# Feed-forward of a token tile placed one tile behind attention instead of two, with the shifted row copied ahead

## The chip, the cores and the metric

The program runs on one Trainium2 chip, on all 8 of its cores. Each core computes one batch element of 512 tokens with 256 features; the cores exchange nothing. The metric is the time of one execution on the device, in microseconds (us), of the slowest core. The kernel before takes 458.95 us in the median of 3 runs (458.87 to 460.09).

## The reference

Two layers stand one after the other. Layer one adds to its input the sum of two branches that read the same normalised rows: a state-space scan, and a two-deep transformer with windowed attention. Layer two (gated linear attention and a routed feed-forward) is not touched by the change. Cut to what matters:

```python
xn = layernorm(x)                                  # 8 x 512 x 256
x = x + state_space(xn) + two_deep(xn)             # layer one
x = x + gated_attention(layernorm(x)) + routed_ffn(layernorm(x))   # layer two

def two_deep(x):
    for l in range(2):
        h = shift_token(x)                         # features 128..255 come from the token before
        q, k, v = split(h @ wqkv[l])               # l2norm and rotary on q, k
        x = x + local_attention(q, k, v) @ wo[l]   # a query sees its own 128 tokens and the 128 before
        h = shift_token(x)                         # again: half of each row is the row before
        h = layernorm(h) * lg[l] + lb[l]
        a, g = split(h @ w1[l] + b1[l])            # 2 x 682 hidden features
        x = x + (a * gelu(g)) @ w2[l] + b2[l]
    return x

def state_space(x):                                # 512 channels, 16 states each
    h_n[t] = exp(-(n + 1) * dt[t]) * h_n[t - 1] + B_n[t] * xa[t]
    y[t] = sum_n h_n[t] * C_n[t]
    return (y * silu(z)) @ out_w + out_b
```

The second `shift_token` is the one that the change is about: the feed-forward of a token needs the attention result of the token before it, so token 0 of a 128-token tile needs the last row of the tile before.

## The kernel before

The transformer branch works on tiles of 128 tokens: 4 tiles in each of 2 depths, 8 in all, in the order of the list `ATT`. They are called tile 0 to tile 7 here; tile g is `(l, t) = (g // 4, g % 4)`. The program is written out by hand for each engine: TensorE (`pe`), ScalarE (`act`), VectorE (`dve`), GpSimd (`pool`) and the DMA queue of SyncE (`sp`). Each runs its own list in order and waits on semaphores. Nothing reorders them, so the place of a call in the source is its place in the engine's queue.

In its iteration g TensorE does, in this order: scores of tile g; the query product of tile g+1; four pairs of transposed probabilities ("pT"), with the value and key products of tile g+1 between them; then the hidden products of the feed-forward of an older tile (`ffn_hidden`, 24 products that the hardware runs as 48); the transposed softmax sums; `attend`; the second feed-forward product of the older tile (`ffn_down`); the transposes of the next tile's query and key; the transposes of the normalised rows for the next feed-forward (`ffn_in`, called nT in the table of banks); and `attend_out` (key "wo"). The function `behind(g)` names the older tile: `ATT[g - 2]`. So hidden and down in iteration g are those of tile g-2, while the shifted rows of tile g-1 are normalised and transposed in iteration g, for use in iteration g+1.

The rows of a feed-forward come about like this. VectorE adds the product "wo" of tile g into `xf`. SyncE then copies the tile from `xf` to `xs`, shifted by one token in the upper half of the features, by three transfers that each add 16 to `shifted[l][t]`: the lower half, rows 0 to 126 of the upper half, and one row that comes from the tile before. In the next iteration VectorE waits for all 48, takes mean and variance (`norm_starts`, lines 1072 to 1077), ScalarE makes the inverse deviation, and VectorE writes the normalised rows (`norm_ends`, line 1081, a tensor_scalar of 128x256 from `xs` to `xs`). TensorE transposes them, ScalarE scales them into `nT` (`ffn_features`), and TensorE makes the hidden products, ScalarE their Gelu (with two loads of its function table around them), VectorE the gate product (`hidden`, line 1306). `ffn_down` must be added into `xf` only when the last row of `xf` has been read.

The state-space branch runs beside it, cut into 32 half steps. Each has two scans on VectorE (line 1144, 128x512), one product with the row C on VectorE (`weigh_states`, 128x1024), and on GpSimd one input product (line 1395) and one sum (line 1410), each of 128x1024. Four half steps (A to D) go with each tile, and three are left for a tail. GpSimd also makes the two scalings of query and key (lines 1380 and 1385).

Products of the transformer branch rotate over four PSUM banks in the order that `block_products()` lists; a product waits until the product four before it has been read out. After tile 7 a tail makes what is left: hidden and down of tile 6, then rows, hidden and down of tile 7, and the output product of the state-space branch. Layer two follows, some 174 us of nearly uninterrupted TensorE.

## Time and profile before

| | |
|---|---|
| time, median of 3 runs | 458.95 us (458.87 to 460.09) |
| the profiled execution: time, span of its slowest core | 460.5 us, 458.7 us (core 3) |
| spans of all cores | 450.8 to 458.7 us |
| TensorE busy | 410.5 us, 90% of the span |
| VectorE, ScalarE, GpSimd busy | 302.2, 259.6, 243.8 us |
| chain that ended last | 71% on TensorE, 13% on VectorE, 5% on ScalarE, 4% DMA |

The profile shows core 3, the slowest. The prediction's sum is a difference against this execution; the median of the runs is 1.5 us below its 460.5 us, and its span 1.8 us below. Per stage of core 3: tile 1's iteration takes 28.4 us, tiles 2 to 7 between 25.3 and 26.2 us each, the tail with the start of layer two about 30 us.

In a timeline a row gives start, duration, engine, line, operation, output and inputs, and in square brackets the idle time just before it and what ended that. Several equal instructions in a row are merged; the duration is then that of all of them.

### The profile page before, as it was taken

The page shows a single profiled execution, that of the slowest core. Times are in us where ns is not written, and L with a number is a line of the kernel's source. Part 1 is how long each engine was busy: PE and PEld are TensorE (multiplying, and loading weights), DVE is VectorE, ACT ScalarE, POOL GpSimd, SP SyncE. Part 2 cuts the span into 40 slices and gives each one's busy share as a digit, 9 for nine tenths or more (in the row PEclk, how much of TensorE's full clock was granted, in tenths as well). Part 3 has the DMA queues.
Part 4 walks back from the last instruction along what each step waited for, and adds up shares of the span by engine and source line. Part 5 has one row for each costly group of instructions (what it writes and reads, how often), then busy time and mean ns, then how long its engine had stood idle before and what let it go on. Part 6 is the DMA issues. An engine that isn't in the chain of part 4 may idle for free.

```text
span 458.7 us, 6553 instructions; the slowest of 8 cores (450.8 to 458.7 us)
## 1 busy us (share of the span) xinstructions
PE 410.5 (90%) x2334; PEld 273.2 (60%) x2334; DVE 302.2 (66%) x509; ACT 259.6 (57%) x592; POOL 243.8 (53%) x140
## 2 busy tenths in 40 slices
PE   1699969579999889999996969998999999999997
PEld 1344426266858576776875867445454445877785
DVE  4392568889899999989969897720678105633321
ACT  2358666548777785868757657434387452352122
POOL 0094038297798999879798965126312004312420
PEclk9999799889999999999997989999999999999999
DMA  6878712001014101103238253000000000000000
GB/s 144 211 171 220 219 45 81 23 7 53 3 34 150 35 25 34 25 8 83 12 125 279 88 175 94 1 0 1 0 1 1 0 0 1 0 1 13 13 1 23
DMA packets 29350, 27.53 MB, mean 60 GB/s; under 512 B 14359, under 2 KB 24166, under 8 KB 29318
## 3 DMA queue, kind: packets, MB, share of 16 engines
q1 hardware_dynamic: 29318, 27.11, 20.5%
q8 instruction: 19, 0.31, 0.3%
q14 instruction: 13, 0.11, 0.1%
HBM read 25.50 MB, written 0.56 MB: 57 GB/s over the span
## 4 chain that ended last, share of the span: by engine, by line
PE 71%; DVE 13%; ACT 5%; DMA 4%; issue 3%; POOL 2%; SPq 1%; DVEq 0%; ACTq 0%; POOLq 0%
PE ps L1699 35%; PE ps L545 30%; DVE one_st L1144 4%; DMA one_xs<-one_xf 3%; PE ps L554 3%; PE ps L664 1%; DVE one_scratch L1066 1%; DMA one_xs<-in_L_attn_x 1%; DVE one_qk L1066 1%; DVE one_ssq L1207 1%; PE ps L1707 1%; ACT one_dt L799 1%; DVE one_xs L1081 1%; DVE one_nmax L1222 1%; ACT one_sm L799 1%
## 5 line engine op out<-in xcount | busy, mean ns | idle before, releaser
L1395 POOL TENSOR_TENSOR one_st<-one_brow,one_xa 128x1024 f32<-128x1024 f32 x32 | 75.4, 2362 | 6.1 <-DMA one_brow<-rows_b 2.1
L1144 DVE TENSOR_TENSOR_SCAN one_st<-ps,one_st 128x512 f32<-128x512 f32 x64 | 74.4, 1205 | 0.0
L1410 POOL TENSOR_TENSOR one_y<-one_y,one_st 128x1024 f32<-128x1024 f32 x29 | 68.5, 2362 | 5.2 <-DVE one_st L1066 5.2
L545 PE MATMUL ps<-one_wqkv,one_hT 128*128 128x512 f32 x96 | 47.7, 624 | 2.3 <-ACT one_sm L799 2.3
L545 PEld LDWEIGHTS ps<-one_hid,one_w 128*128 128x128 f32 (+1 forms) x384 | 44.7, 185 | 4.6 <-issue 2.2
L545 PE MATMUL ps<-one_hid,one_w 128*128 128x128 f32 (+1 forms) x384 | 46.6, 281 | 0.9 <-ACT one_hid L799 0.9
L799 ACT ACTIVATE ps<-one_dt 128x512 f32<-128x512 f32 x64 | 36.5, 603 | 3.9 <-DVE one_st L1144 3.9
L1380 POOL TENSOR_TENSOR one_qk<-one_qk,one_scratch 128x1024 f32<-128x1024 f32 x8 | 18.9, 2358 | 36.5 <-DVE one_scratch L1066 36.5
L799 ACT ACTIVATE one_sm<-ps,one_nmax 128x256 f32<-128x256 f32 (+1 forms) x64 | 27.7, 456 | 15.6 <-DVE one_nmax L1222 15.6
L181 ACT ACT_TABLE_LOAD x26 | 33.4, 1283 | 5.3 <-PE ps L1699 3.9
L1066 DVE TENSOR_TENSOR one_st<-one_st,ps 128x1024 f32<-128x1024 f32 x29 | 35.1, 1210 | 0.2
L2142 POOL TENSOR_TENSOR two_vt<-two_v,two_decay_k 128x1024 f32<-128x1024 f32 x3 | 6.6, 2205 | 47.1 <-PE ps L1699 29.8
L2142 POOL TENSOR_TENSOR two_ogg<-two_og,two_gate 128x512 f32<-128x512 f32 x8 | 10.2, 1277 | 39.5 <-DVE two_og L1986 39.5
L545 PEld LDWEIGHTS ps<-one_wqkv,one_hT 128*128 128x128 f32 x96 | 17.8, 199 | 17.8 <-issue 14.1
L545 PE MATMUL ps<-one_w,one_hid 128*128 128x256 f32 (+2 forms) x96 | 25.2, 405 | 0.5 <-DVE one_hid L1306 0.5
L664 PEld LDWEIGHTS ps<-one_ident,one_sm 128*128 128x128 f32 x112 | 12.5, 141 | 18.4 <-DVE one_scratch L1066 12.8
L664 PE MATMUL ps<-one_ident,one_sm 128*128 128x128 f32 x112 | 15.8, 278 | 8.0 <-DVE one_scratch L1066 7.0
L1222 DVE TENSOR_REDUCE one_nmax<-ps 128x2 f32<-128x512 f32 (+1 forms) x32 | 18.4, 618 | 5.5 <-PE ps L545 5.3
L545 PEld LDWEIGHTS ps<-one_w,one_hid 128*128 128x128 f32 (+2 forms) x96 | 17.5, 196 | 6.5 <-issue 3.7
L1385 POOL TENSOR_TENSOR one_qk<-one_qk,one_rnorm 128x1024 f32<-128x1024 f32 x8 | 15.2, 1902 | 10.5 <-ACT one_rnorm L799 10.3
L545 PE MATMUL ps<-one_hid,one_vv 128*64 128x128 f32 x224 | 15.7, 297 | 4.9 <-DVE one_hid L1306 4.9
L545 PEld LDWEIGHTS ps<-one_kT,one_qT 64*128 64x128 f32 x224 | 14.6, 197 | 6.3 <-issue 6.3
(220 smaller groups left out, 876.1 us busy)
## 6 DMA issues: line engine op xcount, KB each, us to landing
one_brow<-rows_b SPq DMA_DIRECT2D x16, 256.0 KB, 3.5
one_wqkv<-in_L_ffn_wqkv SPq DMA_DIRECT2D x2, 1536.0 KB, 9.3
one_w<-in_L_ffn_w SPq DMA_DIRECT2D x2, 1364.0 KB
one_w<-in_L_ffn_w SPq DMA_DIRECT2D x2, 640.0 KB
one_in_w<-in_L_attn_in_w SPq DMA_DIRECT2D x1, 1024.0 KB, 7.7
one_wo<-in_L_ffn_wo SPq DMA_DIRECT2D x2, 512.0 KB, 9.3
two_wq<-in_L_attn_Wq SPq DMA_DIRECT2D x1, 1024.0 KB, 6.7
two_w1t<-in_W_turned SPq DMA_DIRECT2D x1, 1024.0 KB, 15.3
```

Of the source, the lines that this page charges most:

```text
L181: self.nc.scalar.preload_act_table_set(self.now)
L545: return pe.matmul(out, lhsT, rhs, start=first, stop=last)
L664: last = pe.transpose(bank[:, h, k, :], sm[:, p, h, k * P:(k + 1) * P], ident)
L799: return nc.scalar.activation(out, src, func, **kw)
L1066: return nc.vector.tensor_tensor(out, a, b, op)
L1144: nc.vector.tensor_tensor_scan(s, decay[:, i % 2, :], s, 0.0, ALU.mult, ALU.add).then_inc(scanned, 1)
L1222: nc.vector.tensor_reduce(nmax[:, p, :], bank[:, :, lo:], AX, ALU.max, negate=True)\
L1380: nc.gpsimd.tensor_tensor(qk[:], qk[:], sq[:], ALU.add).then_inc(rotated, 1)
L1395: nc.gpsimd.tensor_tensor(st[:, slot:slot + 2, :], row, xa[:, 2 * half:2 * half + 2, :], ALU.mult)\
L1410: nc.gpsimd.tensor_tensor(rows, rows, st[:, slot:slot + 2, :], ALU.add).then_inc(y_added, 1)
L1699: return pe.matmul(out, lhsT, rhs, start=first, stop=last)
L2142: return nc.gpsimd.tensor_tensor(out, a, b, op)
```

## The change

`behind(g)` becomes `ATT[g - 1]`: iteration g makes the whole feed-forward of tile g-1, whose rows are normalised in the same iteration. So `ffn_in` and `ffn_features` move from the end of the iteration to just ahead of `ffn_hidden`, and VectorE's `norm_ends` from behind the gate products to just behind the scans of half step B. Tile 1's iteration gets a feed-forward (of tile 0) that it did not have; the tail keeps only that of tile 7. The third transfer, one row for the tile after, is now issued an iteration earlier, since the add of `ffn_down` would otherwise overwrite the row that it reads; `add_down` waits for it. The order of the PSUM banks follows. In the tail the two additions of x move ahead, and `stage_two_rates` stands between mean and normalising.

```diff
 def behind(g):
-    return ATT[g - 2] if g >= 2 else None
+    return ATT[g - 1] if g else None
...
-        out += hidden(*behind(g)) if behind(g) else []
+        out += [(("nT",) + behind(g), "act")] + hidden(*behind(g)) if g else []
         out += [(("rb", l, t), "act"), (("oT", l, t), "dve")]
         out += [(("down",) + behind(g), "dve")] if behind(g) else []
         out += [(("qT",) + ahead, "act"), (("kT",) + ahead, "act")] if ahead else []
-        out += [(("nT",) + ATT[g - 1], "act")] if g else []
...
# SyncE
+                if t == 0:
+                    sp.dma_start(xs[0:1, t, P:H], zero_row).then_inc(shifted[l][t], 16)
                 sp.dma_start(xs[:, t, 0:P], xf[:, t, 0:P]).then_inc(shifted[l][t], 16)
                 sp.dma_start(xs[1:P, t, P:H], xf[0:P - 1, t, P:H]).then_inc(shifted[l][t], 16)
-                before = xf[P - 1:P, t - 1, P:H] if t else zero_row
-                sp.dma_start(xs[0:1, t, P:H], before).then_inc(shifted[l][t], 16)
+                if t + 1 < NT:
+                    sp.dma_start(xs[0:1, t + 1, P:H], xf[P - 1:P, t, P:H]).then_inc(shifted[l][t + 1], 16)
...
# TensorE
             if behind(g):
+                ffn_in(*behind(g))
                 ffn_hidden(*behind(g))
...
-            if g:
-                ffn_in(*ATT[g - 1])
             attend_out(l, t)
             ssm_row((l, t, "D"))
-        ffn_hidden(1, 2)
         ssm_row(("tail", 0))
-        ffn_down(1, 2)
         ffn_in(1, 3)
...
# ScalarE
             take(3)
+            if g:
+                ffn_features(*ATT[g - 1])
             widen_sums(g)
...
-            if g:
-                ffn_features(*ATT[g - 1])
-            else:
+            if g == 0:
                 write_decays(0)
...
-        ffn_gates(1, 2)
-        tables.hold(ACT.Exp)
...
# VectorE
             scans((l, t, "B"))
+            if g:
+                norm_ends(*ATT[g - 1])
             if ahead:
                 rotate(*ahead, 1)
                 least_squares(*ahead)
             scans((l, t, "C"))
+            weigh_states((l, t, "B"))
             if behind(g):
                 for b in range(HIDDEN_BANKS):
                     hidden(*behind(g), b)
             if g == 0:
                 mean_rows()
-            if g:
-                norm_ends(*ATT[g - 1])
-            weigh_states((l, t, "B"))
...
-                add_rows(("down",) + behind(g), behind(g)[1])
+                add_down(*behind(g))
...
+        def add_down(l, t):
+
+            if t + 1 < NT:
+                dve.wait_ge(shifted[l][t + 1], 16)
+            add_rows(("down", l, t), t)
...
-        for b in range(HIDDEN_BANKS):
-            hidden(1, 2, b)
+        last_gates()
         norm_starts(1, 3)
-        last_gates()
+        stage_two_rates()
         norm_ends(1, 3)
         half_row(("tail", 1))
-        stage_two_rates()
-        add_rows(("down", 1, 2), 2)
...
# GpSimd
         add_x(0, slice(0, 2), ("down", 1, 1))
+        add_x(1, slice(2, 3), ("down", 1, 2))
         rows(("tail", 0))
...
-        add_x(1, slice(2, 3), ("down", 1, 2))
         add_x(2, slice(3, 4), ("wo", 1, 3))
```

TensorE in iteration 6, before, from the key product of tile 7 (the first row) over the hidden products of tile 4 to attend_out of tile 6; `one_hid` with `one_w_1_59` are the hidden products, with `one_w_1_61` that of `ffn_down`:

```order
L545 MATMUL ps<-one_wqkv_55,one_hT 128x512 x2
L545 MATMUL ps<-one_hid,one_w_1_59 128x128 x20
L545 MATMUL ps<-one_hid,one_w_1_59 42x128 x4
L545 MATMUL ps<-one_bc_94,one_pick_95 128x512
L672 MATMUL ps<-one_ident,one_turned 128x128 x4
L545 MATMUL ps<-one_hid,one_vv 64x128 x16
L545 MATMUL ps<-one_w_1_61,one_hid 128x256 x6
L554 MATMUL ps<-one_ident,one_qk 128x128 x8
L554 MATMUL ps<-one_ident,one_xs 128x128 x2
L545 MATMUL ps<-one_wo_57,one_oT 128x256 x4
```

The same place in the changed kernel, where the hidden products are those of tile 5:

```order
L546 MATMUL ps<-one_wqkv_55,one_hT 128x512 x2
L555 MATMUL ps<-one_ident,one_xs 128x128 x2
L546 MATMUL ps<-one_hid,one_w_1_59 128x128 x20
L546 MATMUL ps<-one_hid,one_w_1_59 42x128 x4
L546 MATMUL ps<-one_bc_94,one_pick_95 128x512
L673 MATMUL ps<-one_ident,one_turned 128x128 x4
L546 MATMUL ps<-one_hid,one_vv 64x128 x16
L546 MATMUL ps<-one_w_1_61,one_hid 128x256 x6
L555 MATMUL ps<-one_ident,one_qk 128x128 x8
L546 MATMUL ps<-one_wo_57,one_oT 128x256 x4
```

The two transposes of `one_xs` moved from ahead of the product with `one_wo` to ahead of the hidden products, which now use what these transposes bring.

VectorE in the same iteration, before, from the rows' statistics to the second of the two products with the row C; line 1081 is `norm_ends`, line 1306 the gate products:

```order
L1072 BN_STATS one_stat<-one_xs 128x6
L1075 BN_AGGR one_mv<-one_stat 128x2
L1077 TENSOR_SCALAR one_var<-one_mv 128x1
L1144 SCALAR_TENSOR_TENSOR one_st<-ps,one_st 128x512 x2
L1066 TENSOR_TENSOR one_qk<-ps,one_rope 128x512
L1207 TENSOR_REDUCE one_ssq<-one_scratch 128x8
L1066 TENSOR_TENSOR one_scratch<-ps,one_rope 128x512
L1212 TENSOR_SCALAR one_ssq<-one_ssq 128x16
L1144 SCALAR_TENSOR_TENSOR one_st<-ps,one_st 128x512 x2
L1306 SCALAR_TENSOR_TENSOR one_hid<-ps,one_col,one_in_w 128x128 x5
L1306 SCALAR_TENSOR_TENSOR one_hid<-ps,one_col,one_in_w 42x128
L1081 TENSOR_SCALAR one_xs<-one_xs,one_mv,one_rstd 128x256
```

The same place in the changed kernel, where line 1077 is now `norm_ends`:

```order
L1068 BN_STATS one_stat<-one_xs 128x6
L1071 BN_AGGR one_mv<-one_stat 128x2
L1073 TENSOR_SCALAR one_var<-one_mv 128x1
L1140 SCALAR_TENSOR_TENSOR one_st<-ps,one_st 128x512 x2
L1077 TENSOR_SCALAR one_xs<-one_xs,one_mv,one_rstd 128x256
L1062 TENSOR_TENSOR one_qk<-ps,one_rope 128x512
L1203 TENSOR_REDUCE one_ssq<-one_scratch 128x8
L1062 TENSOR_TENSOR one_scratch<-ps,one_rope 128x512
L1208 TENSOR_SCALAR one_ssq<-one_ssq 128x16
L1140 SCALAR_TENSOR_TENSOR one_st<-ps,one_st 128x512 x2
L1062 TENSOR_TENSOR one_st<-one_st,ps 128x1024
```

`norm_ends` moved up by five rows and the gate products' places; everything ahead of it stands where it stood. The product with the row C of half step B moved ahead of the gate products.

## Rows read from the trace of the kernel before

**Rows 1.** The page: busy time of TensorE, and the chain that ended last.

```profile
PE 410.5 (90%) x2334; PEld 273.2 (60%) x2334; DVE 302.2 (66%) x509; ACT 259.6 (57%) x592; POOL 243.8 (53%) x140
PE 71%; DVE 13%; ACT 5%; DMA 4%; issue 3%; POOL 2%; SPq 1%; DVEq 0%; ACTq 0%; POOLq 0%
```

**Rows 2.** Timeline of TensorE, iteration 6: scores, hidden products, C row, next scores.

```profile
203.36 0.59 PE L545 MATMUL ps<-one_window,one_ident_bf 128*128 128x512 bf16 x2
...
214.91 5.63 PE L545 MATMUL ps<-one_hid,one_w 128*128 128x128 f32 x48
220.47 0.39 PE L545 MATMUL ps<-one_bc,one_pick 80*128 80x512 bf16 x1
...
229.03 0.59 PE L545 MATMUL ps<-one_window,one_ident_bf 128*128 128x512 bf16 x2
```

**Rows 3.** Timeline of VectorE, the same iteration: last score maxima, scans B, norm_ends.

```profile
206.71 1.29 DVE L1222 TENSOR_REDUCE one_nmax<-ps 128x2 f32<-128x512 f32 x2 [0.34 <-PE ps L545]
...
214.00 2.34 DVE L1144 TENSOR_TENSOR_SCAN one_st<-ps,one_st 128x512 f32<-128x512 f32 x2
...
222.17 0.40 DVE L1081 TENSOR_SCALAR one_xs<-one_xs,one_mv,one_rstd 128x256 f32<-128x256 f32 x1
```

**Rows 4.** Timelines of TensorE and ScalarE in the tail: transposes, nT, hidden products.

```profile
268.39 0.44 PE L554 MATMUL ps<-one_ident,one_xs 128*128 128x128 f32 x2 [2.57 <-DVE one_xs L1081]
269.73 7.17 PE L545 MATMUL ps<-one_hid,one_w 128*128 128x128 f32 x48 [0.90 <-ACT one_hid L799]
268.87 0.81 ACT L799 ACTIVATE one_hid<-ps,one_col 128x128 f32<-128x128 f32 x2 [3.45 <-PE ps L554]
```

**Rows 5.** Timelines of VectorE and GpSimd, two places where they meet.

```profile
170.60 1.63 DVE L1081 TENSOR_SCALAR one_xs<-one_xs,one_mv,one_rstd 128x256 f32<-128x256 f32 x1
265.96 2.38 DVE L1081 TENSOR_SCALAR one_xs<-one_xs,one_mv,one_rstd 128x256 f32<-128x256 f32 x1
170.18 1.90 POOL L1385 TENSOR_TENSOR one_qk<-one_qk,one_rnorm 128x1024 f32<-128x1024 f32 x1 [0.99 <-ACT one_rnorm L799]
266.02 2.17 POOL L1425 TENSOR_TENSOR one_y<-one_y,one_xb 128x1024 f32<-128x1024 f32 x1
```

**Rows 6.** Timeline of GpSimd: first, seventh and eighth product after scaling tile 7.

```profile
224.97 2.36 POOL L1410 TENSOR_TENSOR one_y<-one_y,one_st 128x1024 f32<-128x1024 f32 x1
...
239.42 2.34 POOL L1410 TENSOR_TENSOR one_y<-one_y,one_st 128x1024 f32<-128x1024 f32 x1
241.91 2.35 POOL L1395 TENSOR_TENSOR one_st<-one_brow,one_xa 128x1024 f32<-128x1024 f32 x1
```

**Rows 7.** TensorE after an idle stretch; a window's busy times, then clock granted, DMA.

```profile
69.06 1.09 PE L554 MATMUL ps<-one_ident,one_qk 128*128 128x128 f32 x8 [2.00 <-POOL one_qk L1385]
270.00:271.00 1.00, 1.00 (x6) 1.00 (x7) 0.90 (x2) 0.55 (x2) 0.00 (x0) 0.50 0.40 135
```

**Rows 8.** Timeline of TensorE, iteration 1: end of the key product, next scores.

```profile
88.54 0.38 PE L545 MATMUL ps<-one_bc,one_pick 80*128 80x512 bf16 x1
...
100.12 0.59 PE L545 MATMUL ps<-one_window,one_ident_bf 128*128 128x512 bf16 x2
```

**Rows 9.** Timelines of TensorE and VectorE, iteration 4: first score, scans B.

```profile
152.17 0.38 PE L545 MATMUL ps<-one_window,one_ident_bf 128*128 128x256 bf16 x2
161.51 2.34 DVE L1144 TENSOR_TENSOR_SCAN one_st<-ps,one_st 128x512 f32<-128x512 f32 x2
```

**Rows 10.** Timelines of TensorE, VectorE and the SyncE queue, iteration 7.

```profile
235.87 5.70 PE L545 MATMUL ps<-one_hid,one_w 128*128 128x128 f32 x48
246.88 3.68 PE L545 MATMUL ps<-one_hid,one_vv 128*64 128x128 f32 x32 [3.27 <-DVE one_hid L1306]
...
254.62 1.89 PE L545 MATMUL ps<-one_wo,one_oT 128*128 128x256 f32 x8
240.45 0.43 DVE L1072 BATCH_NORM_STATS2 one_stat<-one_xs 128x6 f32<-128x256 f32 x1 [3.22 <-DMA one_xs<-one_xf]
231.96 5.21 SPq L530 DMA_DIRECT2D one_xs<-one_xf  x1
```

More of the change, by code:

```diff
@@ L256, in block_products @@
         out += [(("qT",) + ahead, "act"), (("kT",) + ahead, "act")] if ahead else []
[L257 removed]
         out += [(("wo", l, t), "dve")]
[L259 removed]
+    out += [(("nT", 1, 3), "act")] + hidden(1, 3) + [(("out", 1), "dve"), (("down", 1, 3), "dve")]
     return out
```

1 line of the change is left out of this document (removed).

## The prediction

> **What bounds the kernel now.** I read the chain of waits first: 71% of what sets the end is TensorE [rows 1]. So a microsecond in which TensorE has to wait is a microsecond of the kernel, and other engines' time counts only where TensorE comes to wait for it. Then the timelines of one iteration. In iteration 6 TensorE starts the scores at 203.36 and the next scores at 229.03, 25.67 us later; the hidden products start at 214.91, right behind the key product, and the next thing (the row C) at 220.47, so they take 5.56 us and 8.56 us follow up to the next scores [rows 2]. VectorE in the same iteration has its last idle time (0.34 us) ahead of the last two maxima at 206.71, then works without a gap up to the scans of half step B, which run from 214.00 to 216.34 [rows 3]. It is bound by its own list, and that list starts from the scores of this iteration. That is the point on which all hangs: before, what TensorE needs for the hidden products was made one iteration earlier.
>
> **The wait inside an iteration.** Now the normalised rows of the same iteration are needed. Up to the scans B nothing moved on VectorE, so `norm_ends` can start at 216.34, which is 12.98 us after the scores. It takes 0.40 us [rows 3]. From the transposes to the hidden products the path over ScalarE takes 269.73 - 268.39 = 1.34 us [rows 4]. Hidden products: 216.34 + 0.40 + 1.34 = 218.08 instead of 214.91, 3.17 us later, and TensorE has nothing else in its queue: the C row, the sums and `attend` stand behind. The two transposes leave the end of the iteration; eight of the kind take 1.09 us [rows 7], so two give back 0.27. Net 2.9 us for each of iterations 2, 3, 5 and 6: 11.6 us. What is late next? VectorE, ScalarE and GpSimd get 2.9 us of slack each, and the 8.56 us behind the hidden products stay TensorE's own.
>
> Iteration 4 is the first of a depth, with half the score and `attend` work. Its scans B end at 163.85, 11.68 us after its scores [rows 9]; 11.68 + 0.40 + 1.34 + 5.56 = 18.98; behind it 8.56 less 0.27 and less half of an `attend` (32 products at the low clock take 3.68 us [rows 10], at the high one about half that, 16 about 0.9) = 7.4. That is 26.4 against its 25.3: +1.1 us. Iteration 1 had no feed-forward. Its key product ends at 88.54, and the next scores start at 100.12 [rows 8]. Hidden products at 88.54 + 1.34 and 0.6 behind other ScalarE work = 90.5, to 96.1, then 8.3 to 104.4: +4.3 us, because its own waits of the second half are filled with the 8.6 us of new work. Together 17.0 us.
>
> **The shared lock.** `norm_ends` took 0.40 us where GpSimd was idle [rows 3], but 1.63 and 2.38 us where it met a GpSimd product, and it ended 0.15 us behind that product both times (172.23 against 172.08, 268.34 against 268.19) [rows 5]. It waits until GpSimd's instruction is over. Before, it stood in the hole in which GpSimd waits for the inverse norms. Now it comes at 12.98 us after the scores. GpSimd's list hangs on the hidden products' end: first product 224.97 - 220.47 = 4.50 us after it, the seventh over at 21.29, the eighth from 21.44 to 23.79 [rows 2, 6]. `norm_ends` comes 8.56 - 0.27 + 12.98 = 21.27 us after it, and where the rows of depth 1 are transposed ahead of the scores (iterations 3, 5, 6) 0.27 later, 21.54: 0.1 us after the eighth product has begun. The wait is then 2.25 us; had it come 0.1 us earlier, nothing. Ends 0 and 2.35 us each; I take 1.6, the mean of the two measured (1.23 and 1.98): 4.8 us. In iteration 4 it comes 1.3 us earlier, at 20.24, inside the seventh product: 1.05 us. In iteration 2 GpSimd has seven products instead of eight, and I take nothing. Together 5.9 us.
>
> **The clock.** A longer hole on TensorE costs more than itself. After 2.57 us without work (and 0.90 more behind the transposes) the granted clock was 0.50, 1.2 GHz, from 270 to 271 [rows 4, 7], and the 48 hidden products took 7.17 instead of 5.63 us: 1.54 more [rows 2, 4]. After 3.27 us idle `attend` took 3.68 us [rows 10]. After 2.00 us idle eight transposes took 1.09 us, the high clock [rows 7]. The new holes: 1.8 us ahead of the transposes and 0.9 behind in iteration 2, where I take half, 0.75; 3.4 and more in iterations 3 to 6: 4 x 1.55 = 6.2. Together 7.0 us, between 0 and 5 x 1.8.
>
> **Iteration 7 and the tail.** Here VectorE waited 3.22 us for the third of the transfers [rows 10], whose issue alone took 5.21 us behind a load from memory. That copy is issued an iteration earlier now; I take the wait as gone. VectorE is there at 240.45 - 3.22 = 237.23; statistics 0.8, scans 2.3: `norm_ends` at 240.3. GpSimd's seventh product ends at 241.76 + 0.27 = 242.03 [rows 6]; hidden products at 242.03 + 0.4 + 1.34 = 243.8, against 235.87 [rows 10]; 5.6 and 1.5 for the clock: 250.9; and 5.6 (8.56 without the transposes of query and key and without `attend_out`) to `attend_out` at 256.5, against 254.62: +1.9 us. Ends: -1.4 with neither lock nor clock, +5.1 if the transfers are still 3.2 late. The tail loses hidden and down of tile 6, but they stood beside the transfers of tile 7 and their normalising: TensorE waits at 268.39 for `norm_ends`, which lost 1.98 us to GpSimd [rows 4, 5]. With the sooner transfers and GpSimd's additions moved ahead this wait may go, so I take -1.9 us, between +0.5 and -3. The added semaphore wait of `add_down` costs nothing: its row was copied some 20 us before; queued behind it are the scans D, which are not late.
>
> **Sum.** 17.0 + 5.9 + 7.0 + 1.9 - 1.9 = 29.9 us. Against the profiled execution 460.5 + 29.9 = 490.4; the median of the runs is 1.5 below that, 488.8 us.
>
> **Rivals.**
> The lock in full. In each of iterations 3, 5 and 6 GpSimd wins and `norm_ends` pays 2.25 us instead of 1.6, in iteration 2 as well, and the clock falls in all five: +1.95 + 2.25 + 0.8 = 5.0 more, 494 us. For it: the 0.1 us above, and that the slowest of eight cores counts. Against: the start of a product is only known to some tenths. The Trainium skill, in SBUF — State Buffer, section "SBUF: two separate sides", calls the pair an exclusive lock held for the whole instruction, and "the other fully blocks": by that rule a `norm_ends` 0.1 us too late pays the whole product, which is this rival; the two rows agree with it.
>
> Light holes. `norm_ends` slips in between two products and the holes of 3 us leave the clock alone in most iterations: 17.0 - 1.4 - 2.3 + 0 to 7 for what falls nevertheless, 472 to 480 us, middle 477. For it: the 0.15 us between products is just where it comes. Against: both holes above 2.5 us in the rows were followed by the low clock.
>
> Faster, by the tail. The feed-forward of tile 6 leaves the tail and TensorE has only to follow: -8.6 us (5.6 + 3.0), in iteration 7 the wait for the transfer (3.2) and half of its 3.68 us go, -5.0; iteration 1 costs 4.3: -9.3, 449.7 us. This decides as soon as the rows of an iteration are normalised by the time its key product ends, 3.2 us earlier than I find. Against: VectorE has no gap between 206.71 and 216.34 that could close [rows 3], and the tail waits for transfers, not for TensorE.
>
> The change does what it says only if the transfers of a tile land within 9 us, before the statistics. They did in all iterations but the seventh. If two more are late by 3 us, that is +6 on top, 495 us.
>
> **Chances.** The sum, 482 to 492 us: 0.50. Lock in full or transfers late, 492 to 500: 0.20. Light holes, 470 to 482: 0.24. Faster by the tail: 0.04; within 0.3% by a mixture: 0.02. The likeliest is the sum, 488.8 us. The range leaves out the faster case, the lower end of the light holes and the end beyond 497: 473 to 497. A change of under 0.3% (1.4 us) can't be told from none here; faster 0.04, same 0.02, slower 0.94.
>
> **What would show it.** In the timeline of TensorE in iterations 2 to 6 a wait for the normalised rows ahead of the two transposes of `one_xs`, 1.8 us or more, and one of 0.9 behind them; iterations of 28.5 to 32 us instead of 25.7. Durations of line 1077 above 0.4 us, each ending with a GpSimd product. Granted clock 0.50 inside the hidden products, and these taking 7 us. In iteration 7 no wait for a transfer on VectorE. The tail from `attend_out` to the hidden products of tile 7 about 13 us instead of 15.1. If TensorE shows no wait there, and the iterations keep 26 us, the prediction is wrong from its first term on; if the waits are 1.8 us and the clock stays, the light case is right.

## The result, and the profile after

The changed kernel takes 499.6 us (median of 4 runs, 499.3 to 529.9), the kernel before 458.9 us (457.8 to 460.1) beside it on the same chip: a ratio of 1.0885, 95% interval 1.0851 to 1.0919, that is 40.7 us more. Forecast were 488.8 us, 29.9 more, with a range up to 497. The direction and the mechanism of the iterations were right; 10.8 us were missed, 9.3 of them behind the last iteration. (In some executions the granted clock of a pair of cores, a die or a whole chip is lower for a stretch, so times are those of the other, undisturbed executions, or of undisturbed cores where the text says so.)

The page of the profile after (span 497.9 us, core 5; the lines answer to [rows 1]):

```profile
PE 424.1 (85%) x2334; PEld 284.2 (57%) x2334; DVE 306.0 (61%) x509; ACT 261.9 (53%) x592; POOL 242.3 (49%) x140
PE   1999886897979879798693925799999999999997
PEclk9998888998999989999797877699999999999999
PE 71%; DVE 11%; ACT 7%; issue 5%; POOL 4%; DMA 1%; DVEq 0%; POOLq 0%; ACTq 0%
```

The span has grown by 39.2 us, TensorE's busy time only by 13.6 with the same 2334 products: two thirds of the loss is TensorE standing still, the rest are products at the lower clock. From about 236 us on the clock row shows 7 tenths four times and 6 once; before, one 7 and one 8 stand there.

TensorE's timeline, iteration 6 (start, duration, engine, line, operation, [idle time before it <- releaser]). It answers to [rows 2]:

```profile
224.20 0.59 PE L546 MATMUL ps<-one_window,one_ident_bf 128*128 128x512 bf16 x2
...
234.03 1.88 PE L546 MATMUL ps<-one_wqkv,one_hT 128*128 128x512 f32 x4
239.66 0.44 PE L555 MATMUL ps<-one_ident,one_xs 128*128 128x128 f32 x2 [3.75 <-DVE one_xs L1077]
241.00 8.65 PE L546 MATMUL ps<-one_hid,one_w 128*128 128x128 f32 x48 [0.90 <-ACT one_hid L797]
...
257.88 0.59 PE L546 MATMUL ps<-one_window,one_ident_bf 128*128 128x512 bf16 x2
```

The iteration takes 33.7 us instead of 25.7. Behind the key product there is a hole of 3.75 us for the normalised rows, one of 0.90 us for ScalarE, and the same 48 hidden products take 8.65 instead of 5.63 us [rows 2]. VectorE's normalising (line 1077) in iterations 2 and 4 to 6, and GpSimd beside the last of them:

```profile
115.95 0.39 DVE L1077 TENSOR_SCALAR one_xs<-one_xs,one_mv,one_rstd 128x256 f32<-128x256 f32 x1
...
175.47 1.32 DVE L1077 TENSOR_SCALAR one_xs<-one_xs,one_mv,one_rstd 128x256 f32<-128x256 f32 x1
206.01 0.92 DVE L1077 TENSOR_SCALAR one_xs<-one_xs,one_mv,one_rstd 128x256 f32<-128x256 f32 x1
237.10 2.50 DVE L1077 TENSOR_SCALAR one_xs<-one_xs,one_mv,one_rstd 128x256 f32<-128x256 f32 x1
...
237.12 2.34 POOL L1394 TENSOR_TENSOR one_st<-one_brow,one_xa 128x1024 f32<-128x1024 f32 x1
```

The operation that takes 0.39 us alone took 2.50 us when it met GpSimd's product: it ended at 239.60, GpSimd at 239.46. Its row even starts 0.02 us ahead of GpSimd's, and on all eight cores of this execution VectorE's row starts 0.02 to 0.06 us ahead in this iteration and takes 2.50 to 2.55 us. Iterations 2 to 7 one by one, from the rows of this core: holes 1.62, 1.62, 3.00, 2.15, 3.75, 6.21 us; line 1077 0.39, 0.39, 1.32, 0.92, 2.50, 2.00 us; hidden products 7.21, 7.36, 7.36, 7.33, 8.65, 8.21 us.

The tail, from the `wo` product of the last tile on, first two rows of the kernel before (output products and the first transposes of layer two), then the changed kernel:

```profile
276.83 7.17 PE L545 MATMUL ps<-one_out_w,one_y 128*128 128x256 f32 x32
284.82 0.41 PE L1707 MATMUL ps<-one_ident,two_xn 128*128 128x128 f32 x2 [0.82 <-DVE two_xn L2005]
...
286.43 1.99 PE L546 MATMUL ps<-one_wo,one_oT 128*128 128x256 f32 x8
292.37 0.49 SPq L484 DMA_DIRECT2D two_wo<-in_L_attn_Wo  x1
292.90 5.29 SPq L538 DMA_DIRECT2D one_xs<-in_L_attn_x  x2
296.67 0.41 DVE L1077 TENSOR_SCALAR one_xs<-one_xs,one_mv,one_rstd 128x256 f32<-128x256 f32 x1 [0.34 <-ACT one_rstd L797]
298.72 7.17 PE L546 MATMUL ps<-one_hid,one_w 128*128 128x128 f32 x48 [0.90 <-ACT one_hid L797]
302.96 0.72 POOL L1430 TENSOR_TENSOR one_xf<-one_xf,one_xs 128x256 f32<-128x256 f32 x1 [8.60 <-DMA one_xs<-in_L_attn_x]
303.64 3.33 POOL L1409 TENSOR_TENSOR one_y<-one_y,one_st 128x1024 f32<-128x1024 f32 x1
307.05 2.17 POOL L1424 TENSOR_TENSOR one_y<-one_y,one_xb 128x1024 f32<-128x1024 f32 x1
...
311.60 3.09 POOL L1424 TENSOR_TENSOR one_y<-one_y,one_xb 128x512 f32<-128x512 f32 x2
313.34 9.86 PE L546 MATMUL ps<-one_out_w,one_y 128*128 128x256 f32 x32 [7.45 <-POOL one_y L1424]
324.02 0.41 PE L1706 MATMUL ps<-one_ident,two_xn 128*128 128x128 f32 x2 [0.82 <-DVE two_xn L2004]
```

Here stands what the prediction did not see. The addition of x for tile 2 was put ahead of the last sums and gates on GpSimd, and GpSimd takes its list in order. x is loaded behind 2.5 MB of weights (line 538; `two_wo` is the last part of them), issued at 292.90, so GpSimd waits 8.60 us, the sums and gates queue up behind it, and TensorE waits 7.45 us for them in front of the output products, which then run at the low clock (9.86 us). From `wo` to the output products it is 26.91 us; before it was 22.21, from 254.62 [rows 10] to 276.83. To the first transposes of layer two it is 37.6 instead of 30.2 us.

### The profile page after: what moved, and what is told of

It reads as the page before. It is cut to its first block, busy times and chain, and to the rows that moved or that the text cites. A ratio compares the mean times of both kernels' runs of the same rounds, so it can differ in the third digit from the quotient of the medians.

```text
span 497.9 us, 6559 instructions; the slowest of 8 cores (493.0 to 497.9 us)
## 1 busy us (share of the span) xinstructions
PE 424.1 (85%) x2334; PEld 284.2 (57%) x2334; DVE 306.0 (61%) x509; ACT 261.9 (53%) x592; POOL 242.3 (49%) x140
## 4 chain that ended last, share of the span: by engine, by line
PE 71%; DVE 11%; ACT 7%; issue 5%; POOL 4%; DMA 1%; DVEq 0%; POOLq 0%; ACTq 0%
PE ps L546 33%; PE ps L1698 32%; DVE one_st L1140 4%; PE ps L555 3%; DVE one_xs L1077 2%; POOL one_y L1409 2%; PE ps L665 1%; ACT one_scratch L797 1%; PE ps L1706 1%; DVE one_scratch L1062 1%; ACT one_hid L797 1%; DVE one_nmax L1218 1%; DVE one_ssq L1203 1%; DVE one_qk L1062 1%; ACT one_dt L797 1%
## 5 line engine op out<-in xcount | busy, mean ns | idle before, releaser
L546 PE MATMUL ps<-one_hid,one_w 128*128 128x128 f32 (+1 forms) x384 | 59.0, 326 | 7.9 <-ACT one_hid L797 5.4
L546 PEld LDWEIGHTS ps<-one_hid,one_w 128*128 128x128 f32 (+1 forms) x384 | 56.0, 227 | 11.1 <-ACT one_hid L797 7.1
L555 PE MATMUL ps<-one_ident,one_xs 128*128 128x128 f32 x24 | 6.0, 367 | 34.7 <-DVE one_xs L1077 34.7
L1384 POOL TENSOR_TENSOR one_qk<-one_qk,one_rnorm 128x1024 f32<-128x1024 f32 x8 | 15.2, 1902 | 40.4 <-ACT one_rnorm L797 40.2
L546 PEld LDWEIGHTS ps<-one_wqkv,one_hT 128*128 128x128 f32 x96 | 18.0, 201 | 17.9 <-issue 14.3
L797 ACT ACTIVATE one_in_w<-ps,one_col 128x128 f32<-128x128 f32 (+1 forms) x48 | 14.8, 363 | 23.9 <-PE ps L546 23.9
L555 PEld LDWEIGHTS ps<-one_ident,one_xs 128*128 128x128 f32 x24 | 3.4, 179 | 40.7 <-DVE one_xs L1077 32.9
L1308 DVE SCALAR_TENSOR_TENSOR one_hid<-ps,one_col,one_in_w 128x128 f32<-128x128 f32 (+1 forms) x48 | 14.2, 342 | 17.0 <-ACT one_in_w L797 14.9
L665 PEld LDWEIGHTS ps<-one_ident,one_sm 128*128 128x128 f32 x112 | 12.9, 145 | 18.9 <-DVE one_scratch L1062 12.7
## 6 DMA issues: line engine op xcount, KB each, us to landing
two_w1t<-in_W_turned SPq DMA_DIRECT2D x1, 1024.0 KB, 15.2
```

The costliest lines, as they stand in the source:

```text
L546: return pe.matmul(out, lhsT, rhs, start=first, stop=last)
L555: last = pe.transpose(bank[:, i * P:(i + 1) * P], source(i), ident)
L665: last = pe.transpose(bank[:, h, k, :], sm[:, p, h, k * P:(k + 1) * P], ident)
L797: return nc.scalar.activation(out, src, func, **kw)
```

## The experiments

Theories: (1) the tail is GpSimd's queue; (2) in the iterations three things add up: the place of the normalising in VectorE's list, the lock between VectorE and GpSimd, and TensorE's clock; (3) iteration 7 lost its wait for the transfers because a row is copied ahead. The rival to (1) is that VectorE makes the gates late, to (2) that the slow products stand beside other work, to (3) that something else in the queue made the copies late.

### The tail: the addition put back, and its load put ahead

```
-        add_x(1, slice(2, 3), ("down", 1, 2))
         rows(("tail", 0))
...
         gates(slice(c, c + 1), HALVES - 3, gated_ready)
+        add_x(1, slice(2, 3), ("down", 1, 2))
```

> The changed kernel (499.6 us) with one edit undone: GpSimd's addition of x for tile 2 stands behind the gates again. Theory 'queue of GpSimd': the 7.45 us for which TensorE waits at the last output product is the gates standing behind an addition that waits 8.60 us for its x; with the addition behind them the wait shrinks to some tenths and the output product also keeps the high clock (9.86 to about 7.2 us): 489.5 to 492.5 us. Rival 'VectorE': the gates are late because the last states are late, the addition only fills a gap: 497 to 500 us, with TensorE still waiting 5 us or more in front of the same product.

> The changed kernel with one edit undone: GpSimd's addition of x for tile 2 stands behind the gates again. Theory 'queue of GpSimd': 5 to 9 us below the changed kernel of the same group, no wait in front of the output products (7.17 instead of 9.86 us), but a longer one in front of the last two transposes of normalised rows, since these lose to the gates now. Rival 'VectorE': within 2 us of the changed kernel.

The second run of this kernel had the changed kernel itself beside it as a base:

> The changed kernel as it is, on the same chip and beside the same runs of the kernel before as the three others of this group: a base for them. Every theory expects 8 to 9.5% above before, and TensorE's wait of 7 to 8 us for GpSimd in front of the output products.

Measured in that group: before 458.8, changed 499.9 (ratio 1.0887, 1.0838 to 1.0936; TensorE's wait in front of the output products 7.25 us), addition put back 492.7 us (1.0731, 1.0682 to 1.0780), so 7.3 us less, as expected. Of the first run (508.3 to 546.2 us) only the timeline of the tail can be read, and it is the same: 22.05 us from `wo` to the output products. The tail of the second run:

```profile
287.23 1.99 PE L546 MATMUL ps<-one_wo,one_oT 128*128 128x256 f32 x8
297.55 2.36 DVE L1077 TENSOR_SCALAR one_xs<-one_xs,one_mv,one_rstd 128x256 f32<-128x256 f32 x1
297.59 2.17 POOL L1424 TENSOR_TENSOR one_y<-one_y,one_xb 128x1024 f32<-128x1024 f32 x1
301.55 7.83 PE L546 MATMUL ps<-one_hid,one_w 128*128 128x128 f32 x48 [0.90 <-ACT one_hid L797]
309.31 7.17 PE L546 MATMUL ps<-one_out_w,one_y 128*128 128x256 f32 x32
317.31 0.41 PE L1706 MATMUL ps<-one_ident,two_xn 128*128 128x128 f32 x2 [0.83 <-DVE two_xn L2004]
```

No wait in front of the output products, 7.17 us at the high clock, and 22.08 us from `wo` to them. One part of the gain is given back at once: GpSimd, no longer blocked, runs its gates beside the normalising, which takes 2.36 instead of 0.41 us; the hidden products start 14.3 us behind `wo` instead of 12.3 and take 7.83 us. To layer two it is then 30.1 us, as long as in the kernel before.

> The changed kernel with the addition left where the change put it, but the load of x for tile 2 issued by SyncE in iteration 7, before the copies of tile 7 and the 2.5 MB of weights, and no longer behind them. If only the order on GpSimd matters (an instruction in front of the gates that waits for a late transfer), this too brings 489.5 to 493 us: the wait of 8.60 us in front of the addition is gone, and the addition itself costs 0.7 us. Rival 'load on GpSimd': the place itself costs, whatever the transfer does: above 495 us. A second rival: SyncE's queue now blocks the copies of tile 7 (it waits for the transposes of tile 6 first): then 'wo' to the hidden products of tile 7 grows from 12.3 us.

```
                     sp.dma_start(xs[:, 0:2], x_rows[0][:, 0:2]).then_inc(x_again[0], 16)
+                    FB.filled(sp, ("nT", 1, 2))
+                    sp.dma_start(xs[:, 2], x_rows[0][:, 2]).then_inc(x_again[1], 16)
...
             load_next(sp, "values_gates")
-            for i in range(2):
-                FB.filled(sp, ("nT", 1, NT - 2 + i))
-                sp.dma_start(xs[:, NT - 2 + i], x_rows[0][:, NT - 2 + i]).then_inc(x_again[1 + i], 16)
+            FB.filled(sp, ("nT", 1, 3))
+            sp.dma_start(xs[:, 3], x_rows[0][:, 3]).then_inc(x_again[2], 16)
```

Its time (532.3 to 536.5 us) can't be compared, but the tail can be read on core 4: `wo` at 297.58, output products at 319.74 without a wait, 22.16 us, and both additions run at once (304.25, 1.95 us). So it isn't the addition (0.7 us) but the transfer it waits for, together with the order of the list. From `wo` to the hidden products it is 15.0 us instead of 12.3, 2.0 of it the normalising, which takes 2.37 us beside a gate as in the rows above; the second rival expected that number for another cause, SyncE's queue, yet the copies of tile 7 were issued 3.2 us behind `wo` as in the changed kernel (300.77 and 289.61).

### The clock: TensorE kept busy in its holes

```
+        def busy(bank, n):
+            for _ in range(n):
+                mm(bank[:, 0:2 * P], ident_bf[:], window[:], True, True)
         def ffn_in(l, t):
+            busy(FB.claim(pe, ("nT", l, t)), FILL[l * NT + t])
             pe.wait_ge(n_ready, l * NT + t + 1)
...
+            busy(FB.claim(pe, ("h", l, t, 0)), 6 if l * NT + t < 7 else 0)
             FB.emptied(pe, ("nT", l, t))
```

> The changed kernel with TensorE kept busy with 256-column products that nobody reads, in front of the two transposes of the normalised rows (14 to 40 of them per iteration) and in front of the hidden products (6). The waits stay, only TensorE's idleness goes. Theory 'clock': hidden products go from 7.2 to 8.6 back to 5.6 to 5.9 us in iterations 2 to 7, about 12 us in all, of which a part may come back as other waits: 486 to 491 us. Rival 'the holes cost only themselves, the slow products stand beside VectorE's work': hidden products fast, time 497 to 500 us. Rival 'other cause of slow products': they stay above 7 us, and the time is 499 to 503 us.

> The changed kernel with TensorE kept busy with 256-column products that nobody reads, in front of the transposes of the normalised rows (14 to 40 per iteration) and in front of the hidden products (6), iterations 2 to 7. Theory 'clock': hidden products 5.6 to 5.9 us in iterations 2 to 6 instead of 7.2 to 8.6; 8 to 12 us below the changed kernel of the same group. Rival 'the slow products stand beside work that is as long': hidden products fast, time within 2 us. Rival 'another cause': they stay above 7 us.

Measured in the second group: 487.9 and 490.0 us, 10 to 12 less than the changed kernel's 499.9. Iteration 7 on core 2:

```profile
262.44 0.44 PE L556 MATMUL ps<-one_ident,one_xs 128*128 128x128 f32 x2 [1.86 <-DVE one_xs L1085]
263.77 5.73 PE L547 MATMUL ps<-one_hid,one_w 128*128 128x128 f32 x48 [0.24 <-ACT one_hid L805]
```

```profile
235.00:250.00 15.00, 14.76 (x120) 1.00 0.20 23
```

The second row is a stretch of the same kernel (us, PE busy, granted clock): clock 1.00 around iteration 6, where the changed kernel has

```profile
235.00:250.00 15.00, 10.36 (x56) 0.77 0.45 51
```

All hidden products of iterations 1 to 7 took 5.73 us, although TensorE waited for the same rows. Iterations 2 to 7 together took 12.0 us less, and 1.4 us of it came back in the tail, where GpSimd's gates were no sooner. So the slow products come from TensorE's idleness ahead of them, they stand on the path that sets the end, and they cost 10 to 12 us. In the first group they took 5.73 us too on core 6 in iterations 4 to 7; on core 7 those of iteration 7 took 7.35.

### Place and lock: the normalising on ScalarE, and moved on VectorE

```
             inverse_root(rstd[:, t:t + 1], var[:, t:t + 1], var_ready, norms[0], rstd_ready)
+            act.wait_ge(rstd_ready, 3 + l * NT + t)
+            run(shift[:, t:t + 1], negmean[:, t:t + 1], ACT.Identity, scale=rstd[:, t:t + 1]).then_inc(shift_ready, 1)
+            act.wait_ge(shift_ready, norms[0])
+            run(xs[:, t, :], xs[:, t, :], ACT.Identity, scale=rstd[:, t:t + 1], bias=shift[:, t:t + 1])\
+                .then_inc(n_ready, 1)
...
             scans((l, t, "B"))
-            if g:
-                norm_ends(*ATT[g - 1])
```

> The changed kernel with the last step of the normalising on ScalarE: two small operations (minus mean times inverse deviation, then scale and shift of 128x256) right behind the inverse deviation, so that it waits neither for VectorE's scans B (2.3 us) nor for GpSimd's lock; what is computed is the same. Theory 'place in VectorE's list, and lock': the transposes of the normalised rows come 1.3 us sooner and 0.9 to 2.1 us more where the lock was paid; the holes in front of them fall from 1.6 - 6.2 us to 0 - 3, and with them part of the low clock: 8 to 15 us below the changed kernel of the same group. Rival 'ScalarE is itself late there' (behind the copies of the turned exponentials): the holes stay, and the time is within 3 us of the changed kernel.

Measured: 484.1 us, 1.0536 (1.0488 to 1.0584) of before, 15.8 us less than the changed kernel, a little more than expected. Iteration 5 on core 4:

```profile
197.78 0.60 ACT L799 ACTIVATE one_xs<-one_xs,one_shift,one_rstd 128x256 f32<-128x256 f32 x1
198.43 0.44 PE L557 MATMUL ps<-one_ident,one_xs 128*128 128x128 f32 x2 [0.55 <-ACT one_xs L799]
200.14 5.70 PE L548 MATMUL ps<-one_hid,one_w 128*128 128x128 f32 x48 [1.28 <-issue]
```

ScalarE's operation is slower (0.60 us) than VectorE's alone (0.39), but it stands next to the deviation it needs and is never locked out in these rows. The hole ahead of the transposes falls to 0.55 us in iterations 2, 3, 5 and 6; the one behind them grows from 0.9 or 1.0 to 1.23 or 1.28. Place and lock went together here, so the next kernel moves the place alone:

```
+            if g:
+                norm_ends(*ATT[g - 1])
             scans((l, t, "B"))
-            if g:
-                norm_ends(*ATT[g - 1])
```

> The changed kernel with one thing moved: VectorE normalises the rows ahead of the scans B and not behind them; it stays on VectorE, inside GpSimd's lock. Theory 'place in VectorE's list': the transposes come up to 2.3 us sooner less 0.6 us for which VectorE now waits for the deviation; the holes of 1.6 us vanish, those of 2.1 to 3.7 fall to under 1, hidden products of iterations 2 to 5 take 5.7 us: 485 to 490 us, two thirds or more of what normalising on ScalarE gave (15.8 us). Rival 'lock': the operation still takes 1.3 to 2.5 us wherever it meets a GpSimd product, and only the iterations that had no lock gain: 493 to 497 us.

Undisturbed cores (0, 1, 4 to 7) of the profiled execution took 480.5 to 486.6 us, against 492.3 to 497.7 us for the changed kernel's cores in the group before: about 11 us less, two thirds of what ScalarE gave. VectorE on core 5 in iterations 2 to 6, ahead of it the GpSimd product beside the first:

```profile
115.36 2.34 POOL L1394 TENSOR_TENSOR one_st<-one_brow,one_xa 128x1024 f32<-128x1024 f32 x1
...
115.93 1.92 DVE L1077 TENSOR_SCALAR one_xs<-one_xs,one_mv,one_rstd 128x256 f32<-128x256 f32 x1 [0.51 <-ACT one_rstd L797]
146.27 2.03 DVE L1077 TENSOR_SCALAR one_xs<-one_xs,one_mv,one_rstd 128x256 f32<-128x256 f32 x1 [0.51 <-ACT one_rstd L797]
175.41 0.71 DVE L1077 TENSOR_SCALAR one_xs<-one_xs,one_mv,one_rstd 128x256 f32<-128x256 f32 x1 [0.51 <-ACT one_rstd L797]
202.90 1.71 DVE L1077 TENSOR_SCALAR one_xs<-one_xs,one_mv,one_rstd 128x256 f32<-128x256 f32 x1 [0.51 <-ACT one_rstd L797]
231.75 1.45 DVE L1077 TENSOR_SCALAR one_xs<-one_xs,one_mv,one_rstd 128x256 f32<-128x256 f32 x1 [0.51 <-ACT one_rstd L797]
```

Both theories are partly right. The place gives most; but the operation that was free in iterations 2 and 3 now meets a GpSimd product there (117.85 against 117.70), and the holes ahead of the transposes stay at 1.48 and 1.60 us and the hidden products at 7.36; in iterations 4 to 6 the holes fall to 0.71, 1.28 and 1.01 us. The lock isn't a price at one place, it is a price wherever GpSimd is at work. The Trainium skill says in "SBUF — State Buffer", section "SBUF: two separate sides", that whichever of the two starts first gets the shared pair of ports for the whole instruction and the other fully blocks. The two pairs of rows shown agree on the whole instruction (239.60 against 239.46 in the changed kernel, 117.85 against 117.70 here); on who wins, the first pair doesn't show it, since VectorE's row starts at 237.10, 0.02 us ahead of GpSimd's, and it is VectorE that waits.

### Other work in the hole: attend first

```
+            if g:
+                attend(l, t)
                 ffn_in(*behind(g))
                 ffn_hidden(*behind(g))
```

> The changed kernel (499.9 us beside 458.8) with attend of the tile moved ahead of the transposes of the normalised rows: TensorE has 2 us of work of its own to do while VectorE is still in the scans B. Theory 'place': the holes in front of the transposes (1.6, 1.6, 3.0, 2.1, 3.7, 6.2 us) shrink by 2 us each, the two of 1.6 vanish; net 9 to 12 us, and the hidden products of iterations 2 and 3 stay at 5.7 us (another 3): 487 to 491 us if the clock falls in the others still, 483 if it recovers in two of them too. Rival: the bank of attend, held longer, makes the down product wait for VectorE (attend's result is divided only behind the hidden rows), about 1 us per iteration, and eats most of it: 494 us or more.

Measured 504.8 us, 1.1004 (1.0977 to 1.1031): 4.9 us slower than the changed kernel, where the theory expected 9 to 12 us of gain. The rival's "494 us or more" holds, and it named the right resource, but it expected about 1 us per iteration and a gain nearly eaten up, not a loss. (In this kernel the last bank of hidden products takes the place of attend's result before that is divided, so attend's part of the output is lost; it is read for its waits. What a kernel that kept it would take is not shown.) Iteration 6 on core 7:

```profile
245.00 1.97 PE L547 MATMUL ps<-one_hid,one_vv 128*64 128x128 f32 x32 [1.27 <-ACT one_hid L800]
246.90 0.44 PE L556 MATMUL ps<-one_ident,one_xs 128*128 128x128 f32 x2
248.24 3.84 PE L547 MATMUL ps<-one_hid,one_w 128*128 128x128 f32 x32 [0.90 <-ACT one_hid L800]
253.41 2.16 PE L547 MATMUL ps<-one_hid,one_w 128*128 128x128 f32 x16 [1.33 <-DVE one_hid L1311]
...
259.33 1.33 PE L547 MATMUL ps<-one_w,one_hid 128*128 128x256 f32 x4 [1.22 <-DVE one_oT L1065]
```

The hole in front of the transposes is gone (in iteration 4 alone 1.41 us of it stays), but attend itself waits 1.27 us for the turned exponentials, and with four banks for all products of the blocks the third bank of hidden products waits 1.33 us for VectorE and the down product 1.22 us. The holes were moved and multiplied.

### The parts together

> The changed kernel with three edits together: normalising on ScalarE (484.1 alone), GpSimd's addition of x for tile 2 behind the gates again (-7.3 alone), and attend moved between the transposes of the normalised rows and the hidden products, where TensorE waits 0.9 to 1.3 us for ScalarE. If the gains add up: 484.1 - 7.3 - 7 x 1.2 - 3 x 1.6 for hidden products that keep the clock = 463.6, middle of 461 to 468 us. Rival: the holes were only moved, the wait for VectorE's hidden rows takes their place: 470 to 477 us.

Measured 477.6 to 482.3 us, above both ranges; the rival was right in kind: the hidden products keep the high clock up to iteration 6 (5.73 us), but the down product waits 1.22 us for attend's division in each of these iterations. (A bank is taken too early here as well: the sums' turned copy falls on attend's result, so the output is wrong and only waits are read.)

> The changed kernel with all three together: normalising on ScalarE (-15.8 alone), GpSimd's addition of x behind the gates (-7.3 alone), and unread products in TensorE's remaining holes (6 to 60 of them per iteration). If lock and place, tail, and clock are all that the change cost beside the work of iteration 1, the sum is 499.9 - 15.8 - 7.3 - 1.6 for each of the 4 iterations in which the products were still slow and 1.5 to 3 us in the tail: 466 to 471 us. What is left above 458.8 is then the bare place of the feed-forward in the iteration: 2 us for each of five or six iterations. Rival: the parts overlap, since the same hole is counted in two of them: 473 to 480 us.

Measured 472.2 us in one undisturbed execution, its cores at 464.9 to 470.4 us; undisturbed cores of the five others lie at 464.8 to 474.0. The kernel before took 458.9 to 462.3 us beside it, so 10 to 13 us stay; the changed kernel was not in this group, and against the 499.9 us that it took in another, 28 are won back. The hidden products of iterations 5 and 6 on core 7:

```profile
197.25 5.73 PE L550 MATMUL ps<-one_hid,one_w 128*128 128x128 f32 x48 [0.36 <-ACT one_hid L808]
...
225.37 5.73 PE L550 MATMUL ps<-one_hid,one_w 128*128 128x128 f32 x48 [0.36 <-ACT one_hid L808]
```

The parts nearly add up (466 to 471 expected, 1 us missed; they overlap a little). From the scores of iteration 1 to layer two, core 7 needs 14.9 us more than core 3 before, where the changed kernel needed 40.7 more. The hidden products keep the high clock (5.73 us) in iterations 1 to 6, and iterations 2, 3, 5 and 6 take 27.9 to 28.1 us: 1.9 to 2.3 us more in each, the bare price of making the rows in the iteration that needs them. It is 0.8 us in iteration 4 and 4.0 in iteration 1. Iteration 7 costs 4.3 us more than before, with a hole of 4.29 us for the rows on ScalarE and hidden products at 7.36 us in spite of the filling, and the tail is 2.9 us shorter than before.

### Iteration 7, and the kernel before made faster

> The kernel before with half of the change alone: the feed-forward stays two tiles behind, only the row for the next tile's shift is copied one iteration sooner. Theory: in iteration 7 VectorE's wait of 3.22 us for the third transfer goes, and with it TensorE's hole of 3.27 us in front of attend and the low clock there (3.68 to about 1.9 us): 3 to 5 us faster, 454 to 456 us. Rival: VectorE's wait was not what TensorE waited for, or another transfer of the three lands as late: within 1.4 us of before, 457.5 to 460 us.

The half of the change that copies the row ahead, alone. Its two fastest executions took 475.2 and 475.4 us beside 474.7 for before's one (the granted clock of every core stood at 0.72 to 0.81 in the stretches read between 50 and 175 us): no gain, a miss. VectorE in iteration 7:

```profile
253.80 0.43 DVE L1074 BATCH_NORM_STATS2 one_stat<-one_xs 128x6 f32<-128x256 f32 x1 [3.01 <-DMA one_xs<-one_xf]
```

It still waits 3.01 us, as it waited 3.22 before [rows 10], with the third copy long done (issued at 218.59, ahead of the other two by 25 us). SyncE had issued the second layer's w1 6.7 us ahead of the copies (236.50, 243.23); in the kernel before 7.1 us (222.56, 229.68), in the changed one 14.8 us (243.69, 258.53). So the load was moved behind the copies:

```
                     load_next(sp, "setup")
-                    load_next(sp, "hidden")
                 if g == 7:
+                    load_next(sp, "hidden")
```

> The kernel before with one edit: the 2nd layer's large load (w1) is issued by SyncE behind the copies of tile 6 and not ahead of them. In 'row_ahead' VectorE still waited 3.01 us for the copies in iteration 7 although the third was long done, so it is not the third copy but what stands ahead of the copies in the queues that makes them late. Theory 'a large load ahead of small copies': the wait of 3.22 us goes, with it TensorE's hole of 3.27 us and the low clock behind it: 3 to 5 us below before, 454 to 456 us. Rival: the copies are late because of the many small loads ahead of them: the wait stays, within 1.4 us of before.

Measured 456.2 us in the median of the undisturbed executions, beside 459.0 before: 0.9934 (0.9911 to 0.9958), 2.9 us faster, a little less than expected. VectorE's wait for the copies in iteration 7 is gone, and the issue of the third copy takes 1.03 us instead of 5.21 [rows 10]. The small loads still stood ahead of the copies, so the rival falls. TensorE's hole ahead of attend is 1.25 us instead of 3.27, and attend takes 1.97 us:

```profile
229.77 1.03 SPq L530 DMA_DIRECT2D one_xs<-one_xf  x1
235.99 0.42 DVE L1072 BATCH_NORM_STATS2 one_stat<-one_xs 128x6 f32<-128x256 f32 x1
242.41 1.97 PE L545 MATMUL ps<-one_hid,one_vv 128*64 128x128 f32 x32 [1.25 <-DVE one_hid L1306]
...
259.70 0.43 DVE L1072 BATCH_NORM_STATS2 one_stat<-one_xs 128x6 f32<-128x256 f32 x1 [2.11 <-DMA one_xs<-one_xf]
263.64 0.69 PE L554 MATMUL ps<-one_ident,one_xs 128*128 128x128 f32 x2 [3.90 <-DVE one_xs L1081]
```

Part of the gain is given back in the tail: the load now stands 12.7 us ahead of the copies of tile 7, with other loads between as before, and VectorE waits 2.11 us for these (0.35 before); the last transposes wait 3.90 us instead of 2.57 [rows 4].

> The kernel before (feed-forward two tiles behind) with the large load behind the copies, the row copied ahead, and the normalising on ScalarE. Beyond load_later: in the tail TensorE's wait of 1.7 to 2.6 us for the normalised rows, 2 us of which are GpSimd's lock, goes: 451 to 454 us. Rival: ScalarE bounds the iterations once it has the normalising too, or the wait in the tail is for the copies: within 1 us of load_later.

Measured 454.9 us, 0.9914 (0.9890 to 0.9938). Faster than before, and by 1.3 us in the medians than load_later, but the intervals overlap. The wait in the tail did not go, as the theory had it: TensorE waits 2.55 us there for rows that ScalarE now writes, and VectorE 2.31 us for the copies, which is what the rival said.

> The kernel before with the large load behind the copies, the row copied ahead, the normalising on ScalarE (454.9 us beside 459.1 together), and 20 and 6 unread products in TensorE's two holes of the tail (2.55 and 0.90 us). Clock theory: the last hidden products fall from 8.4 to 5.7 us: 452 to 453 us. Rival: the output products behind them then wait for GpSimd's gates, which are no sooner: 454 to 456 us, with a wait in front of them.

Measured 453.7 to 456.1 us in four executions (0.9861, 0.9819 to 0.9902, with before at 458.9 to 462.3 in that group). The last hidden products fell from 8.41 to 7.36 us only, so the clock theory missed its number, and no wait came in front of the output products, so the rival's reason fell too; against before_best it can't be told apart. Faster than both kernels, by about 1%, are therefore the three variants of the kernel before, and the plainest of them moves one load.

## Why the prediction was right or wrong

**The wait inside an iteration: right.** Forecast were holes of about 1.8 us ahead of the transposes where no lock is paid, and 0.9 us behind; measured 1.62 and 0.90 in iterations 2 and 3. Iteration 1: +4.3 forecast, +4.4 measured. That the waits hang on the place of the normalising is shown by act_norm, where they fall to 0.55 us, and by norm_before_b in iterations 4 to 6; in iterations 2 and 3 of the latter what the place gave was lost to GpSimd again.

**The lock: right in kind, a bit too large.** 7.6 us with iteration 7 (4.8 + 1.05 + 1.73) forecast; the excess of line 1077 over 0.39 us is 0.93 + 0.53 + 2.11 + 1.61 = 5.2 us. It missed iteration 3, where the operation came just before the end of a product (0.39 us), and iteration 5 (0.92). Iteration 6 paid all of it (2.50 us), though its row starts 0.02 us ahead of GpSimd's, where the forecast had taken nothing for an operation that comes first. Whether the operation comes a tenth before or behind the start of a product could not be read from the trace of before; the bounds of 0 and 2.35 us could.

**The clock: the term was too small.** Forecast 0.75 + 6.2 + 1.5 = 8.5 us; measured, as the excess of the hidden products over 5.63 us, 1.58 + 1.73 + 1.73 + 1.70 + 3.02 + 2.58 = 12.3. It fell in all six iterations, behind holes of 1.62 and 0.90 us as well, where half was taken, and in iterations 6 and 7, with the longest holes (3.75 and 6.21 us), it cost 3.0 and 2.6 us where 1.55 and 1.5 were taken. filled_2 shows 10 to 12 us on the path.

The scores of iteration 1 to `wo` of tile 7 grew by 33.3 us against 31.8 forecast; the errors of lock and clock cancel in part.

**The tail: this step failed.** Forecast -1.9 us from `wo` on, measured +7.4 to the first transposes of layer two (37.6 against 30.2 us): 9.3 of the 10.8 us that were missed. The prediction took "GpSimd's additions moved ahead" as a gain only, and put what the moved addition waits for at nothing: it waits 8.60 us for its x, with the sums and gates queued behind it, and TensorE 7.45 us for these. Half of its argument held: the hidden products of tile 7 came 12.3 us behind `wo` (about 13 forecast, 15.1 before), and the normalising took 0.41 us instead of 2.38, but only because GpSimd stood still. The wait then moved to the output products. add_back_2 shows 7.3 us of it. The rest is the forecast gain of 1.9 us, which did not come with the addition put back either: there the normalising meets a gate and the tail is as long as before (30.1 us).

**Iteration 7: the wait went, but not for the reason named, and that is luck.** VectorE's wait for a transfer went, as forecast; the iteration grew by 3.0 us against 1.9 forecast, the difference being the clock. The cause named was the third copy; row_ahead shows that copying it ahead leaves the wait at 3.01 us, and load_later that it goes with the load out of the way. In the changed kernel the load is issued as long after the scores of iteration 6 as before (19.5 and 19.2 us), but the iteration takes 33.7 us instead of 25.7, so the copies come 14.8 us behind a load that needs 15.2 us to land. That this is why the wait went there is argued from these rows; no run moves the load in the changed kernel.

**Rivals.** "The lock in full" gave 494 us by another sum than the one that happened; of it only the clock in all iterations and iteration 6 came true, and that its band, 492 to 500 us, holds the measured time is luck. "Light holes" and "faster by the tail" fell. That the tail could be slower by a blocked GpSimd stood in none of them.

## What to carry to other kernels

An instruction moved ahead on an engine that works in order brings its wait along: find the transfer it needs in the issuing queue, and name what it holds up. When a product is brought nearer to its consumer, price three things, the place in the producer's list, a lock with another engine wherever that one works, and the clock behind the hole; here some 15 us stayed when the other two and the tail were mended (4.0 of them in the first iteration), list and lock with part of the clock were 16 us, and the clock 10 to 12, overlapping. And a large load issued a few microseconds ahead of small copies can make these late: issue it behind them.

## What the runs showed of the hardware that was not expected

- TensorE's granted clock fell behind holes of only 1.62 and 0.90 us with 0.44 us of transposes between them (48 products 7.21 and 7.36 instead of 5.63 us, granted clock 0.78 and 0.77). In iteration 1, behind one hole of 1.54 us, it did not (5.70 us). It stayed at 1.00 (2.4 GHz) when the same waits were filled with small bfloat16 products of 0.11 us each. In act_norm it fell in some iterations behind 0.55 and 1.23 us (7.36 us) and not in others (5.70 and 5.73 us).
- An operation of 0.39 us on VectorE took up to 2.55 us beside GpSimd, in the tail of add_back_2 2.36 us. In iteration 6 of the changed kernel this happened on all eight cores although VectorE's row starts 0.02 to 0.06 us first: being ahead by so little in the trace did not spare it the wait.
- VectorE waited 3.0 to 3.2 us (0.8 to 4.0 on the eight cores of the kernel before) for small copies inside SBUF when a load of 1 MB was issued 7 us ahead of them, and the issue of the last of them took 5.2 us instead of 1.0; with 14.8 us between, or with the load behind them, it did not wait.
